# Key projections over four PSUM banks, and constant matmuls ahead of the first data

### What is the reference?

```python
def _L1_xattn_ref(hidden_states, cross_attention_states, ..., k_proj_w, ...):
    k = (cross_attention_states @ k_proj_w.T).reshape(B, KV, NUM_KV_HEADS, HEAD_DIM).transpose(0, 2, 1, 3)
    k = rmsnorm(k, k_norm_w)          # k * rsqrt(mean(k*k) + 1e-5) over the 128 of a head
    ...
x = x + _L0_xattn_ref(_layernorm(x), ctx_4096, ...)   # clip/round both, then matmul
x = x + _L0_ffn_ref(_layernorm(x), ...)
x = x + _L1_xattn_ref(_layernorm(x), ctx_4096, ...)
x = x + _L1_ffn_ref(_layernorm(x), ...)
```

### What does the change do?

Projection n goes to bank 0, 1, 4 or 5 in turn and waits for the scaling of tile n-4 in place of n-2; the turn of tile n-2 keeps its place and its wait. TensorE multiplies a constant 128x128 bf16 tile into bank 7, 64 times ahead of the first piece and 20 times after each of the first three pieces. The loops over key steps on ScalarE and VectorE are written out, and that on TensorE runs over four steps a turn.

```diff
--- before.py
+++ after.py
@@ -46,6 +46,7 @@
 SC_IOTA, SC_BEFORE, SC_PLACE, SC_TILE8, SC_N, SC_N8 = 0, 512, 640, 644, 648, 648 + STEPS
 SC_COLS = SC_N8 + STEPS
 CROSS_BANKS = [6, 7, 2, 3]
+K_BANKS = [0, 1, 4, 5]
 V_BANKS = [[0, 1, 4, 5], [0, 1, 2, 3]]
 TURN_BANKS = {1: [6, 7, 4, 5], 2: [4, 5, 6, 7], 3: [4, 5, 6, 7]}
 
@@ -202,6 +203,7 @@
 
         const_in = sem("const_in")
         eps_set = sem("eps_set")
+        ones_set = sem("ones_set")
         x_loaded = sem("x_loaded")
         start_in = [sem(f"start_in{c}") for c in range(C)]
         nat_loaded = [sem(f"nat_loaded{b}") for b in range(B)]
@@ -553,12 +555,12 @@
             def k_tail(half, i, par):
                 norm_hi(8 * half + i, par, kT_hi[:, REP * half:REP * half + REP, bass.ds(i * P, P)], cst[:, 11:12])
 
-            def k_step(half, i, par):
-                norm_square(8 * half + i, par, k_square[:, par, :], bank[par])
-                if not (isinstance(i, int) and i < 2):
-                    k_tail(half, i - 2, par)
+            def k_step(half, i):
+                norm_square(8 * half + i, i % 2, k_square[:, i % 2, :], bank[K_BANKS[i % 4]])
+                if i >= 2:
+                    k_tail(half, i - 2, i % 2)
                 elif half:
-                    k_tail(0, 6 + i, par)
+                    k_tail(0, 6 + i, i)
 
             def v_cut_piece(i):
 
@@ -573,16 +575,12 @@
                     layer_norm_std(0, 0, T)
                 for r, pieces in START_PIECES[i]:
                     cut(r, r % 2, cut_target(r)[0], [1.0, W_SCALE][r % 2], pieces)
-                k_step(0, i, i % 2)
+                k_step(0, i)
             for slot in range(2):
                 act.wait_ge(ring_in[slot], 32)
-            for u in range(2):
-                k_step(1, u, u)
-                v_cut_piece(u)
-            with act.Fori(1, 4) as m:
-                for u in range(2):
-                    k_step(1, 2 * m + u, u)
-                    v_cut_piece(2 * m + u)
+            for i in range(8):
+                k_step(1, i)
+                v_cut_piece(i)
             k_tail(1, 6, 0)
             k_tail(1, 7, 1)
 
@@ -850,7 +848,7 @@
 
             nc.vector.memset(eps[:], EPS).then_inc(eps_set, 1)
             nc.vector.memset(eps_q[:], EPS * Q_SCALE).then_inc(eps_set, 1)
-            nc.vector.memset(ones_b[:], 1.0)
+            nc.vector.memset(ones_b[:], 1.0).then_inc(ones_set, 1)
             nc.vector.memset(nmax[:], P_LIFT)
             for p in range(C):
                 for r in range(2):
@@ -864,12 +862,12 @@
                 norm_lo(8 * half + i, par, kT_hi[:, hs, bass.ds(i * P, P)], kT_lo[:, hs, bass.ds(i * P, P)],
                         cst[:, 11:12])
 
-            def k_step(half, i, par):
-                norm_scale(8 * half + i, par, k_unit, bank[par])
-                if not (isinstance(i, int) and i < 2):
-                    k_tail(half, i - 2, par)
+            def k_step(half, i):
+                norm_scale(8 * half + i, i % 2, k_unit, bank[K_BANKS[i % 4]])
+                if i >= 2:
+                    k_tail(half, i - 2, i % 2)
                 elif half:
-                    k_tail(0, 6 + i, par)
+                    k_tail(0, 6 + i, i)
 
             def v_cut_piece(i):
                 piece = bass.ds(i * 512, 512)
@@ -936,19 +934,13 @@
                     cut(r, r % 2, hi, lo, [1.0, W_SCALE][r % 2], pieces)
                 if i >= 5:
                     quantise_tokens(i - 5)
-                k_step(0, i, i % 2)
+                k_step(0, i)
             quantise_tokens(3)
-            for u in range(2):
-                k_step(1, u, u)
-                v_cut_piece(u)
-            with dve.Fori(1, 3) as m:
-                for u in range(2):
-                    k_step(1, 2 * m + u, u)
-                    v_cut_piece(2 * m + u)
-            for i in range(6, 8):
-                k_step(1, i, i % 2)
+            for i in range(8):
+                k_step(1, i)
                 v_cut_piece(i)
-                quantise_context(i - 6)
+                if i >= 6:
+                    quantise_context(i - 6)
             k_tail(1, 6, 0)
             turned_q1(0)
             turned_q1(1)
@@ -1332,35 +1324,43 @@
                                               w_lo[:, half, c * 512:(c + 1) * 512])) for c in range(C)])
 
 
-            def k_step(half, i, par):
+            def warm_up(count):
+                for _ in range(count):
+                    nc.tensor.matmul(bank[7][:, 0:P], ones_b[:], ones_b[:], start=True, stop=True,
+                                     skip_group_check=True)
+
+            def k_step(half, i, u):
                 n = 8 * half + i
-                wait(pe, n_unit, n - 1)
+                wait(pe, n_unit, n - 3)
                 if isinstance(n, int) and n == 0:
 
+                    pe.wait_ge(ones_set, 1)
+                    warm_up(64)
                     for c in range(C):
                         pe.wait_ge(cut_lo, 2 * (c + 1))
                         mm = three(bank[0][:], [((cT_hi[:, c, 0:P], cT_lo[:, c, 0:P]),
                                                  (wk_hi[:, 0, c * 512:(c + 1) * 512],
                                                   wk_lo[:, 0, c * 512:(c + 1) * 512]))],
                                    start=(c == 0), stop=(c == C - 1))
+                        if c < C - 1:
+                            warm_up(20)
                     mm.then_inc(n_proj, 1)
                 else:
-                    kv_project(i, par, half, wk_hi, wk_lo).then_inc(n_proj, 1)
+                    kv_project(i, K_BANKS[u], half, wk_hi, wk_lo).then_inc(n_proj, 1)
                 if not (isinstance(n, int) and n < 2):
-                    norm_turn(n - 2, par, k_unit)
+                    norm_turn(n - 2, u % 2, k_unit)
 
             for i in range(4):
                 if i == 2:
                     pe.wait_ge(const_in, 48)
-                k_step(0, i, i % 2)
+                k_step(0, i, i)
             pe.wait_ge(cut_lo, C * 3)
-            with pe.Fori(2, 4) as m:
-                for u in range(2):
-                    k_step(0, 2 * m + u, u)
+            for i in range(4, 8):
+                k_step(0, i, i - 4)
             pe.wait_ge(cut_lo, C * 4)
-            with pe.Fori(0, 4) as m:
-                for u in range(2):
-                    k_step(1, 2 * m + u, u)
+            with pe.Fori(0, 2) as m:
+                for u in range(4):
+                    k_step(1, 4 * m + u, u)
             norm_turn(14, 0, k_unit)
 
             def v_step(half, i, par):
```

### What did one profiled run look like?

The page is one execution under the profiler, slowest core; times in us unless marked ns, Lnnn a source line. Parts: engine busy times, 40 slices in busy tenths (PEclk is TensorE's granted clock), DMA queues, the critical chain, the costliest instruction groups (busy, mean ns, idle before and its releaser), DMA issues.

```text
span 659.6 us, 11304 instructions
## 1 busy us (share of the span) xinstructions
PE 598.1 (91%) x2898; PEld 278.2 (42%) x2898; DVE 463.2 (70%) x1083; ACT 407.8 (62%) x1115; POOL 260.9 (40%) x203
## 2 busy tenths in 40 slices
PE   4979999999998999997889898989898999995997
PEld 1435544444443444442434343434344444443443
DVE  4896886667677778786787778777877635477333
ACT  4766434655563778779988888888885534432200
POOL 0390012344520355557877777777774000003000
PEclk9998999999999999999999999999999999997999
DMA  7921102444420397967998888888888655410001
GB/s 224 422 93 64 65 0 81 159 160 159 159 74 22 64 217 178 228 160 146 188 185 158 162 158 160 159 162 159 160 159 194 240 233 191 191 65 0 1 1 65
DMA packets 179602, 93.41 MB, mean 142 GB/s; under 512 B 170344, under 2 KB 170472, under 8 KB 175728
## 3 DMA queue, kind: packets, MB, share of 16 engines
q1 hardware_dynamic: 179568, 93.02, 55.5%
HBM read 50.00 MB, written 1.05 MB: 77 GB/s over the span
## 4 chain that ended last, share of the span: by engine, by line
PE 30%; issue 26%; POOL 25%; DVE 11%; ACT 3%; DMA 2%; POOLq 1%; SPq 0%; DVEq 0%; ACTq 0%
PE bank L1306 25%; POOL arena L483 19%; POOL arena L473 5%; PE bank L1619 1%; DMA arena<-in_stream 1%; DMA arena<-in_ffn_scale 1%; PE bank L1653 1%; DVE arena L1056 1%; DVE arena L1005 1%; DVE arena L963 1%; DVE arena L819 1%; DVE arena L883 1%; ACT arena L527 1%; DVE arena L839 1%; DVE ln_st L813 1%
## 5 line engine op out<-in xcount | busy, mean ns | idle before, releaser
L1306 PE MATMUL bank<-arena 128*128 128x512 f16 (+1 forms) x2448 | 549.9, 381 | 48.2 <-DVE arena L1134 23.8
L1306 PEld LDWEIGHTS bank<-arena 128*128 128x128 f16 (+1 forms) x2448 | 235.8, 98 | 341.1 <-issue 53.3
L483 POOL TENSOR_TENSOR arena<-arena 128x512 f16<-128x512 f32 x128 | 148.1, 1157 | 56.6 <-ACT arena L726 55.6
L1153 DVE CUSTOM_DVE_ANT_0 arena<-bank,arena 128x512 f32<-128x512 f32 x128 | 87.8, 686 | 29.4 <-PE bank L1306 21.1
L731 ACT ACTIVATE arena<-arena,lift 128x512 f32<-128x512 f32 x128 | 91.8, 717 | 24.4 <-DVE lift L1156 22.2
L809 DVE SCALAR_TENSOR_TENSOR arena<-arena 128x512 f16<-128x512 f32 (+1 forms) x104 | 72.3, 748 | 34.7 <-ACT arena L507 34.7
L507 ACT ACTIVATE arena<-arena 128x512 f16<-128x512 f32 (+1 forms) x104 | 57.6, 616 | 39.7 <-PE bank L1306 34.8
L726 ACT ACTIVATE arena<-arena 128x512 f16<-128x512 f32 x128 | 78.5, 614 | 0.0
L473 POOL TENSOR_TENSOR arena<-arena 128x512 f16<-128x512 f32 x32 | 45.0, 1407 | 66.8 <-DVE arena L1075 66.8
L453 POOL TENSOR_TENSOR arena<-arena 128x1024 f32<-128x1024 f32 x11 | 25.9, 2358 | 50.5 <-ACT arena L609 50.5
L527 ACT ACTIVATE bank<-bank 128x128 f32<-128x128 f32 x128 | 33.8, 264 | 17.1 <-PE bank L1306 16.4
(11 more groups left out here) (150 smaller groups left out, 521.2 us busy)
## 6 DMA issues: line engine op xcount, KB each, us to landing
arena<-in_stream SPq DMA_DIRECT2D x28, 1024.0 KB, 4.9
arena<-in_ffn_scale SPq DMA_DIRECT2D x11, 768.0 KB, 4.8
arena<-in_ffn_int SPq DMA_DIRECT2D x11, 512.0 KB, 3.2
arena<-arena SPq DMA_TRANSPOSE x160, 3.2
arena<-in_stream SPq DMA_DIRECT2D x8, 256.0 KB, 5.9
arena<-in_nat SPq DMA_DIRECT2D x2, 1024.0 KB, 9.9
arena<-in_x SPq DMA_DIRECT2D x1, 1024.0 KB, 7.5
out<-arena SPq DMA_DIRECT2D x4, 256.0 KB, 2.2
```

Of the source, the lines that this page charges most:

```text
L483: nc.gpsimd.tensor_tensor(p_nat[u][:, S2:2 * S2], xn[:, (u + 2) % 4, :], p_nat[u][:, 0:S2], ALU.subtract).then_inc(p_lo, 1)
L1153: nc.vector.tensor_tensor_reduce(xn[:, (u + 2) % 4, :], bank[u % 4][:], mask[:, u % 2, :], -1.0, BIG, ALU.add, ALU.min, nmax[:, u % 4, 0:1 ...
L1306: mm = nc.tensor.matmul(out_ap, w, m, start=start and n == 0, stop=stop and n == 3 * len(pairs) - 1, skip_group_check=True)
```

### What were the times without the change?

| What | Value |
|---|---|
| median of the runs | 661.91 us |
| profiled execution | 661.35 us, span 659.6 us |
| PE busy | 598.1 us (91%) |
| DVE busy | 463.2 us (70%) |
| ACT busy | 407.8 us (62%) |
| POOL busy | 260.9 us (40%) |
| granted TensorE clock, whole span | 0.989 |

### What was expected?

VectorE was taken to bound the key steps until 49.6 us, TensorE from 49.7 us. Start 1.1, short waits 0.6 and middle 2.9 sum to 4.6 us off 661.9: 657.3 us, range 654.9 to 659.9.

### Did it help?

About level: a run takes 0.34% less time than it did.

The kernel with the change takes 659.25 us (median), the kernel before 661.93 us beside it; the ratio is 0.9966, 95% interval 0.9953 to 0.9979. That is 2.3 us less (661.93 x 0.0034), with 1.4 to 3.1 us inside the interval; the medians themselves lie 2.7 us apart. One execution of each kernel ran slow as a whole (801.11 and 908.11 us) and is left out of the ratio. The forecast was 657.3 us, 4.6 us less.

What follows compares the result with a forecast made beforehand.

Steps and rivals of the forecast that it cites:

- the start: First projections, as data pieces land: constant products keep TensorE at the higher clock, so these end 1.1 us sooner.
- short waits: VectorE's chain after the first projections: a few short waits for roots go, 0.6 us in all.
- the middle: TensorE's 3.17 us wait for VectorE to scale the ninth tile: four banks let a projection run in it, 2.9 us.
- VectorE hold TensorE up until 49.6 us: Key steps: VectorE all but full from 24 to 49.6 us; then TensorE's pace, a projection and a turn every 3 us.
- one projection less behind the long wait: After TensorE's 3.17 us wait for the ninth tile's scaling: one projection less remains, 2.6 to 3.0 us.
- the clock still drop in the middle: TensorE waits about as long before the turn, so the clock drops and the slow times move to the next projection.
- the 1.7 us that the forecast set aside for that case: Middle wait: if the clock holds there, 1.7 us more go, beyond the 4.6 us sum.
- everything after the keys shift: Stages after the key steps: all move earlier, as VectorE has idle time and they start from TensorE's end; no separate size.
- The rival named in the forecast: Start: constant products delay first projections about 1 us each time, programs stall, banks' gain is lost; 664 us, slower 0.03.

### Why was the prediction right about the direction and wrong about the size?

The forecast was 657.3 us, 4.6 us less, from 1.1 us at the start, 0.6 us of short waits and 2.9 us in the middle. Measured were 659.25 against 661.93 us, ratio 0.9966 (0.9953 to 0.9979): 2.3 us less, half of it.

The main cause of the gain is the four banks. They let TensorE do one key projection in the time in which it stands waiting for VectorE. With the four banks and no constant products, the stretch from the scaling of the ninth key tile to the first token product takes 27.79 us, against 29.81 us before: 2.0 us less. That kernel took 1.4 us less in all (0.5 to 2.3). With the constant products alone the stretch keeps its 29.81 us, and that kernel took 0.6 us less (0.3 more to 1.5 less). The two sum to 2.0 us, and the change measured 2.3.

Point by point:

- The forecast had VectorE hold TensorE up until 49.6 us and the key steps go at TensorE's pace from there: right. Behind the long wait TensorE's projections and turns still follow each other every 3.03 us.
- The forecast had one projection less behind the long wait, 2.6 to 3.0 us, with 2.9 us in the sum: the mechanism was right, the term was mis-sized at 2.9 us and measured 2.0. This is the largest miss. A projection of 2.6 us is indeed gone from behind the wait. But the first thing there is now the turn (the transposition on TensorE) of the ninth tile, and it needs one of only two PSUM banks for turned tiles, which VectorE frees with its cut of an older tile right after the scaling. In the change the turn begins 0.81 us after the scaling has ended, where the projection used to begin after 0.16 us: 0.65 us lost. With four banks for the turns too, it began after 0.06 us; that kernel took no less time than the kernel before (ratio 1.0007, 0.9994 to 1.002), because the edit brought a wait of 2.46 us of its own further on. 2.6 less 0.65 is the 2.0 that was measured.
- The forecast let 0.6 us of short waits of VectorE for ScalarE's roots go: this term is nil. From the scaling of the second key tile to that of the ninth it took 28.33 us before and 28.35 us with the change (21.23 to 49.58 us). The short waits are still there. By the trace ScalarE makes these roots late because it has stood for VectorE's own statistics just ahead of them (1.87 us, before and with the change), so an earlier projection did not help.
- The first projection takes its data in four pieces as they land. The forecast had the first projections end 1.1 us sooner, with 0.5 us taken off because twenty products may still run when the fourth piece of data is ready: right where the clock stays up, and that is not in each execution. With the constant products alone and the data ready as before, the ninth tile was 1.08 us early; in a second trace of the change it was 1.47 us early, 0.53 of them because the data came sooner, and the products held the fourth piece up by 0.6 us. In the first trace TensorE stood 2.47 us before the second piece of data, the clock fell to the lower of its two levels (three matmuls took 1.46 us in place of 0.82), the twenty products behind it took 2.13 us in place of 1.28, and they held the fourth piece up by 1.9 us: the ninth tile came 0.70 us late, 0.31 of them because the data came later. When a piece lands differs between executions. The average over twelve executions is the 0.6 us above, whose interval includes zero. The term was 1.1 us in the sum and is about half of that. What pays are the products between the pieces: with the banks and only the 64 products ahead of the data the ratio was 0.9993 (0.9978 to 1.0007), no better than with the banks alone (0.9979), and with fifty more behind the first piece the median was 1.9 us lower than with the 64 only.
- The forecast had the clock still drop in the middle: right in most traces. A wait of 3.16 or 3.17 us came in seven traces, and the clock fell around it in six; in the seventh, with a bridge of fifty products at the start, it stayed up, and the 1.7 us that the forecast set aside for that case came off (1.68 us). It stayed up too behind the wait of 3.07 us in the kernel with four banks for the turns.
- The forecast had everything after the keys shift: it does in the work, but not in each execution. In one trace of the change a lead of 1.28 us became 0.34 us behind, in the query stage, which the change does not touch. Both kernels wait 1.51 us there; behind it the same six matmuls took 2.72 us and 1.46 us. In the second trace of the change they took 1.46 us, and it ended 3.1 us ahead. Kernels without the one or the other part of the change had such a fall there as well: with four banks alone the six matmuls took 2.65 us, with the constant products alone 2.02 us. The one trace of the kernel before is of an execution at its highest mean clock (0.989): of 35 executions of it those at a mean granted clock of 0.989 took 661.0 us on average and those at 0.981 took 663.4. For the change it is 657.9 us at 0.989 and 661.6 us at 0.981. Whether the change has more of them is open; its mean clock over the executions was 0.984, that of the kernel before 0.986, and no run was made to tell that from chance. The two figures are no fair pair either, since the granted clock of the kernel before reads 1.00 over its slow first matmuls.

The sum as measured is 2.0 us of banks, by the traces, and 0.6 us of start, by the runs: 2.6 us, which the interval of 1.4 to 3.1 us holds. The rival named in the forecast, that the constant products delay the first projections by more than they save, did occur in one of two traces, but its price was 0.4 us (0.70 us less the 0.31 us by which the data came later) and the banks' gain was not given back.

The Trainium skill, "TensorE: Matmul & The Clock Gate", under "What's actually happening", says that the number of slow matmuls with which the same kernel starts differs from run to run. The traces agree: the same 64 constant products, from 1.13 us on, took 5.04 and 5.13 us in the two traces of the change, and 5.55, 5.79 and 6.51 us in those of other kernels that begin with them. The same page of the Trainium skill, under "Seeing it yourself", warns that the recorded clock events have been seen to be unreliable. The trace of the kernel before agrees: its granted clock reads 1.00 from 0 to 12 us, while its matmuls there take 0.49 us each (three in 1.46 us), so the start was read from durations and not from the clock's figure.

### What carries over to other kernels?

When an extra buffer takes a wait away, look at what the engine does next in its own order and which buffer that needs: the gain ends where the second wait begins, and that one is priced from the rows as well. Constant matmuls that are to hold the clock should bridge the real gap between pieces and should not still run when the next piece is there; both depend on when transfers land, so their worth is an average over executions and not the difference of two traces. A change of 2 us in a kernel where one fall of the clock costs 1.6 us can't be judged by a profiled execution of each: compare the stretch that the change touches, and take the total from many runs.

### What did the runs show of the hardware?

Waits of the same length are followed by either clock. A wait of 3.17 us in the middle was followed by a projection at 4.44 us with four banks alone, and one of 3.16 us by a projection at 2.75 us with the bridge of fifty products. Shorter waits can be followed by the lower clock too. The wait of 1.51 us in the query stage was followed by matmuls at the lower clock, for part or all of them, in four of the eight traces (2.72, 2.72, 2.65 and 2.02 us for six) and by matmuls at the higher clock in the others, that of the kernel before among them (1.46 us). Near 310 us TensorE waits for a transfer: a wait of 1.55 us there was followed by twelve matmuls in 4.38 us in one trace (banks, and products ahead only) and in 2.75 us in another (four banks alone). A wait of 2.65 us before the second piece, in the kernel with the products ahead only, left the clock up (0.82 us for three). The length of a wait alone did not tell whether the clock would fall.

Earlier data did not help a TensorE at the lower clock. In the kernel without constant products and with four banks for the turns, the fourth piece was ready at 13.38 us, 0.48 us sooner than in the kernel before. The thirty matmuls of the start took 9.72 us there and 8.77 us before, and the ninth tile was scaled 0.29 us later (49.17 against 48.88 us).

Two VectorE instructions of the quantisation take 2.07 and 2.16 us for the last token tile and 0.42 and 0.80 us for the one before it. GpSimd is at work on the context (128x2048) while the last tile is quantised. With the change they take 2.08 and 2.17 us. The excess over the tile before is 3.0 us, about the size of TensorE's wait of 3.17 us behind them. The row sum that follows them beside the same GpSimd work keeps its 0.69 us. No run took the two engines apart, so that GpSimd is the cause is not shown.
